# The last tile of a recurrent layer with a coupling network: its attention, its rotation and its store, and the order of the small layers

## The edit

The attention chunks 4 to 7 of the last tile come behind layer 4 of its cycle 1, and so do their two evictions on ScalarE. The rotation of the last tile is taken in two halves (feature chunks 0, 1, 4, 5 and 2, 3, 6, 7), and silu, multiplication, addition and store follow half by half. In every period the layers 2 to 4 of the next tile's cycle 0 stand ahead of those of this tile's cycle 2, on TensorE and ScalarE, with the banks exchanged to match.

```diff
--- before.py
+++ after.py
@@ -100,17 +100,17 @@
             for j in range(4):
                 place(("u", k + 1, j), 2 * j)
                 place(("v", k + 1, j), 2 * j + 1)
-        place(("l2", k, 2, 0), 0)
-        place(("l2", k, 2, 1), 1)
         if k + 1 < NT:
-            place(("l2", k + 1, 0, 0), 2)
-            place(("l2", k + 1, 0, 1), 3)
-        place(("l3", k, 2), 4)
+            place(("l2", k + 1, 0, 0), 0)
+            place(("l2", k + 1, 0, 1), 1)
+        place(("l2", k, 2, 0), 2)
+        place(("l2", k, 2, 1), 3)
         if k + 1 < NT:
-            place(("l3", k + 1, 0), 5)
-        place(("l4", k, 2), 6)
+            place(("l3", k + 1, 0), 4)
+        place(("l3", k, 2), 5)
         if k + 1 < NT:
-            place(("l4", k + 1, 0), 7)
+            place(("l4", k + 1, 0), 6)
+        place(("l4", k, 2), 7)
 
     with ExitStack() as ctx:
         e_ = ctx.enter_context
@@ -332,11 +332,18 @@
                     else:
                         sync.wait_ge(s_out[k % 2], 16 * (k // 2))
                     sync.dma_start(out=xr[k % 2][:], in_=xt[k]).then_inc(s_xr[k % 2], 16)
-                if k >= 1:
+                if k == NT:
+                    for h in range(2):
+                        sync.wait_ge(s_fin, NT + h)
+                        sync.dma_start(
+                            out=yt[NT - 1].rearrange("p (g h f) -> p g h f", g=2, h=2)[:, :, h, :],
+                            in_=xr[(NT - 1) % 2][:].rearrange("p (g h f) -> p g h f", g=2, h=2)[:, :, h, :]
+                        ).then_inc(s_out[(NT - 1) % 2], 16)
+                elif k >= 1:
                     sync.wait_ge(s_fin, k)
                     sync.dma_start(out=yt[k - 1], in_=xr[(k - 1) % 2][:]).then_inc(s_out[(k - 1) % 2], 16)
             sync.wait_ge(s_out[0], 16 * (NT // 2))
-            sync.wait_ge(s_out[1], 16 * (NT // 2))
+            sync.wait_ge(s_out[1], 16 * (NT // 2 + 1))
 
         @block.gpsimd
         def _(pool):
@@ -507,18 +514,20 @@
                     evict(k, 1)
                 gelu_pre(k, 1, 2)
                 gelu_pre(k, 1, 3)
-                if k >= 1:
+                if k >= 1 and k + 1 < NT:
                     evict(k, 2)
-                    if k + 1 < NT:
-                        cast_x(k + 1)
+                    cast_x(k + 1)
                 gelu2(k, 1, 0)
                 gelu2(k, 1, 1)
                 gelu3(k, 1)
-                if k >= 1:
+                if k >= 1 and k + 1 < NT:
                     evict(k, 3)
                 tanh_k(k, 1)
                 if k >= 1:
                     tanh_out(k - 1)
+                if k + 1 == NT:
+                    evict(k, 2)
+                    evict(k, 3)
                 for j in range(4):
                     if k + 1 < NT:
                         gelu_u(k + 1, j)
@@ -527,18 +536,22 @@
                         keep_uv(k + 1, j)
                 if k + 1 < NT:
                     cast_scan(k + 1)
+                    gelu2(k + 1, 0, 0)
+                    gelu2(k + 1, 0, 1)
                 gelu2(k, 2, 0)
                 gelu2(k, 2, 1)
                 if k + 1 < NT:
-                    gelu2(k + 1, 0, 0)
-                    gelu2(k + 1, 0, 1)
+                    gelu3(k + 1, 0)
                 gelu3(k, 2)
                 if k + 1 < NT:
-                    gelu3(k + 1, 0)
+                    tanh_k(k + 1, 0)
                 tanh_k(k, 2)
-                if k + 1 < NT:
-                    tanh_k(k + 1, 0)
-            tanh_out(NT - 1)
+            for h in range(2):
+                act.wait_ge(s_out3, NT + h)
+                if h == 0:
+                    act.wait_ge(s_fin, NT - 1)
+                z, g = [ct(b).rearrange("p (g h d) t -> p g h d t", g=2, h=2)[:, :, h, :, :] for b in (Zb, Gb)]
+                act.activation(out=g, in_=z, func=AF.Silu).then_inc(s_tg, 1)
 
         @block.vector
         def _(dve):
@@ -702,14 +715,16 @@
                         mul(j + 1)
                     add(j)
 
-            def rotate(k):
-                x = xn[k % 3]
+            def coefficients(k):
                 dve.wait_ge(s_tk[2], k + 1)
                 settle(coupling(2))
                 dve.tensor_mul(out=kt[0][:], in0=tk[2][:], in1=be2[:])
                 settle(dve.tensor_mul(out=kt[1][:], in0=tk[2][:], in1=al2[:]))
                 dve.tensor_sub(out=al3[:], in0=al2[:], in1=kt[0][:])
                 settle(dve.tensor_add(out=be3[:], in0=be2[:], in1=kt[1][:]))
+
+            def rotate(k):
+                x = xn[k % 3]
                 dve.tensor_mul(out=ct(Zb), in0=whole(al3), in1=ct(x))
                 dve.wait_ge(s_halo, k + 1)
                 dve.wait_ge(s_cast, k + 1)
@@ -720,6 +735,35 @@
                 dve.tensor_sub(out=ct(Zb)[:, 4:6, :], in0=ct(Zb)[:, 4:6, :], in1=ct(x)[:, 0:2, :])
                 dve.tensor_add(out=ct(Zb)[:, 6:8, :], in0=ct(Zb)[:, 6:8, :],
                                in1=ct(x)[:, 2:4, :]).then_inc(s_out3, 1)
+
+            def rotate_half(k, h):
+
+                x = xn[k % 3]
+                u, w = slice(2 * h, 2 * h + 2), slice(4 + 2 * h, 6 + 2 * h)
+                both = [ct(b).rearrange("p (g h d) t -> p g h d t", g=2, h=2)[:, :, h, :, :] for b in (Zb, x)]
+
+                def four(b):
+                    return b[:].unsqueeze(1).unsqueeze(1).broadcast_to([P, 2, 2, TT])
+
+                dve.tensor_mul(out=both[0], in0=four(al3), in1=both[1])
+                dve.wait_ge(s_halo, k + 1)
+                dve.wait_ge(s_cast, k + 1)
+                dve.tensor_mul(out=both[1], in0=four(be3), in1=both[1]).then_inc(s_zm, 1)
+                dve.wait_ge(s_zm, k + 1 + h)
+                first, second = (ALU.add, ALU.subtract) if h == 0 else (ALU.subtract, ALU.add)
+                dve.tensor_tensor(out=ct(Zb)[:, u, :], in0=ct(Zb)[:, u, :], in1=ct(x)[:, w, :], op=first)
+                dve.tensor_tensor(out=ct(Zb)[:, w, :], in0=ct(Zb)[:, w, :], in1=ct(x)[:, u, :],
+                                  op=second).then_inc(s_out3, 1)
+
+            def finish_half(k, h):
+                dve.wait_ge(s_tg, k + 1 + h)
+                dve.wait_ge(s_ev, 4 * k + 4)
+                g, s, o = [ct(b).rearrange("p (g h d) t -> p g h d t", g=2, h=2)[:, :, h, :, :]
+                           for b in (Gb, sv_[k % 2], xr[k % 2])]
+                dve.tensor_mul(out=g, in0=g, in1=s).then_inc(s_f2, 1)
+                dve.wait_ge(s_f2, k + 1 + h)
+                dve.wait_ge(s_xr[k % 2], 16 * (k // 2 + 1))
+                dve.tensor_add(out=o, in0=g, in1=o).then_inc(s_fin, 1)
 
             def finish(k):
                 dve.wait_ge(s_tg, k + 1)
@@ -778,6 +822,7 @@
             for k in range(NT):
                 cycle1(k)
                 if k >= 1:
+                    coefficients(k - 1)
                     rotate(k - 1)
                 cycle2(k)
                 if k + 1 < NT:
@@ -786,8 +831,11 @@
                     normalise(k + 2)
                 if k >= 1:
                     finish(k - 1)
-            rotate(NT - 1)
-            finish(NT - 1)
+            coefficients(NT - 1)
+            rotate_half(NT - 1, 0)
+            rotate_half(NT - 1, 1)
+            finish_half(NT - 1, 0)
+            finish_half(NT - 1, 1)
 
         @block.tensor
         def _(pe):
@@ -954,30 +1002,37 @@
             attention(0, 7)
 
             for k in range(NT):
-                if k >= 1:
-                    for e in range(6):
+
+                cut = [0, 6, 7, 8] if k + 1 < NT else [0, 4, 4, 4]
+                if k >= 1:
+                    for e in range(cut[0], cut[1]):
                         attention(k, e)
                 layer2(k, 1)
                 if k >= 1:
-                    attention(k, 6)
+                    for e in range(cut[1], cut[2]):
+                        attention(k, e)
                 layer3(k, 1)
                 if k >= 1:
-                    attention(k, 7)
+                    for e in range(cut[2], cut[3]):
+                        attention(k, e)
                 layer4(k, 1)
+                if k >= 1:
+                    for e in range(cut[3], NCH):
+                        attention(k, e)
                 if k + 1 < NT:
                     pe.wait_ge(s_cast, k + 2)
                     for j in range(4):
                         u_net(k + 1, j)
                         v_net(k + 1, j)
+                if k + 1 < NT:
+                    layer2(k + 1, 0)
                 layer2(k, 2)
                 if k + 1 < NT:
-                    layer2(k + 1, 0)
+                    layer3(k + 1, 0)
                 layer3(k, 2)
                 if k + 1 < NT:
-                    layer3(k + 1, 0)
+                    layer4(k + 1, 0)
                 layer4(k, 2)
-                if k + 1 < NT:
-                    layer4(k + 1, 0)
 
     return nc
 
```

## The computation

```python
xn = layernorm(x)                                # over the 1024 features
S  = scan(a * s + (1 - a) * xn)                  # over time
s  = S @ W.T + b + depthwise_conv5(xn) + conv_b  # "attention"
gf = global_net(mean over time of xn)            # one number for a batch row
out = xn
for _ in range(3):                               # three cycles
    h = gelu(out @ w1 + b1)                      # 1024 -> 1024
    h = gelu(h @ w2 + b2)                        # -> 512
    h = gelu(h @ w3 + b3)                        # -> 256
    tf = sigmoid(h @ w4 + b4)                    # -> 1
    coupling = 0.1 + adaptive_range * (0.7 * gf + 0.3 * tf - 0.5) * 2
    out = out + coupling * twist(out)            # [p_r, -p_i, -o_r, o_i]
x = x + s * silu(out)
```

## Where the time went without the edit

| | before |
|---|---|
| median of 3 runs | 795.82 us (795.53 to 905.68) |
| the profiled execution's own time | 794.59 us |
| its span on the slowest core | 793.0 us (the cores: 785.8 to 793.0) |
| TensorE products busy | 684.6 us (86%) |
| VectorE busy | 656.0 us (83%) |
| ScalarE busy | 545.8 us (69%) |
| chain that ended last | PE 78%, DMA 7%, DVE 6%, ACT 4%, issue 4% |
| granted TensorE clock, mean of the slowest core | 0.951 |

### One profiled run, no edit

The page is one execution under the profiler, slowest core; times in us unless marked ns, Lnnn a source line. Parts: engine busy times, 40 slices in busy tenths (PEclk is TensorE's granted clock), DMA queues, the critical chain, the costliest instruction groups (busy, mean ns, idle before and its releaser), DMA issues.

```text
span 793.0 us, 16803 instructions; the slowest of 8 cores (785.8 to 793.0 us)
## 1 busy us (share of the span) xinstructions
PE 684.6 (86%) x6048; PEld 573.8 (72%) x6048; DVE 656.0 (83%) x937; ACT 545.8 (69%) x1083; POOL 44.5 (6%) x83
## 2 busy tenths in 40 slices
PE   0375577999999999999999999999999999999840
PEld 0254254888888888888888888888888888888720
DVE  1796753879999898989898989898989898987865
ACT  0126223769696969787878787878787888878641
POOL 5000000000101010101010101010101010100000
PEclk9978886999999999999999999999999999999955
DMA  8999940003131414141313141314131313121111
GB/s 156 315 288 263 329 144 36 2 1 121 55 121 54 120 55 120 55 120 55 121 54 121 55 121 55 121 54 121 54 111 63 82 67 89 60 107 55 54 53 53
DMA packets 13279, 80.83 MB, mean 102 GB/s; under 512 B 2064, under 2 KB 2064, under 8 KB 4112
## 3 DMA queue, kind: packets, MB, share of 16 engines
q1 hardware_dynamic: 12480, 75.06, 28.6%
q0 software_dynamic: 720, 4.72, 3.7%
HBM read 67.68 MB, written 16.81 MB: 107 GB/s over the span
## 4 chain that ended last, share of the span: by engine, by line
PE 78%; DMA 7%; DVE 6%; ACT 4%; issue 4%; ACTq 0%; DVEq 0%; SPq 0%
PE pb L850 22%; PE pb L880 14%; PE pb L826 13%; PE pb L838 12%; PE pb L883 9%; DMA xr<-x_n 6%; PE pb L860 6%; DVE bnst L564 2%; PE pb L868 2%; DMA Gb<-x_n 1%; ACT h L437 1%; ACT h L424 1%; PE pb L805 1%; DVE Vs L690 0%; ACT h L431 0%
## 5 line engine op out<-in xcount | busy, mean ns | idle before, releaser
L850 PE MATMUL pb<-h,w2b 128*128 128x256 bf16 x1536 | 183.3, 279 | 14.9 <-ACT h L424 13.2
L850 PEld LDWEIGHTS pb<-h,w2b 128*128 128x128 bf16 x1536 | 151.6, 100 | 42.1 <-issue 22.0
L424 ACT ACTIVATE h<-pre,svec_s 128x256 bf16<-128x256 f32 x256 | 115.8, 522 | 43.8 <-DVE pre L669 41.7
L880 PE MATMUL pb<-svb,wtsb 128*128 128x256 bf16 x1024 | 134.5, 275 | 2.0 <-issue 1.8
L826 PE MATMUL pb<-xnb,w1b 128*128 128x256 bf16 x1024 | 126.4, 276 | 0.0
L880 PEld LDWEIGHTS pb<-svb,wtsb 128*128 128x128 bf16 x1024 | 99.6, 98 | 18.0 <-issue 5.9
L826 PEld LDWEIGHTS pb<-xnb,w1b 128*128 128x128 bf16 x1024 | 100.4, 98 | 16.2 <-issue 1.2
L431 ACT ACTIVATE h<-pb,svec_s 128x256 bf16<-128x256 f32 x192 | 78.7, 471 | 38.5 <-PE pb L850 36.6
L883 PE MATMUL pb<-xnb,diag 128*128 128x256 bf16 x640 | 91.9, 274 | 0.0
L838 PE MATMUL pb<-xnb,w1b 128*128 128x256 bf16 x512 | 87.5, 272 | 0.0
L621 DVE TENSOR_TENSOR_SCAN scanb<-a_s,carry,xn 128x256 f32<-128x256 f32 x128 | 83.9, 733 | 0.1
(11 more groups left out here) (108 smaller groups left out, 923.4 us busy)
## 6 DMA issues: line engine op xcount, KB each, us to landing
xn<-x_t SPq DMA_DIRECT2D x16, 1024.0 KB, 6.9
xr<-x_t SPq DMA_DIRECT2D x16, 1024.0 KB, 10.9
y_t<-xr SPq DMA_DIRECT2D x16, 1024.0 KB, 3.9
xr<-x_n SPq DMA_DIRECT2D x7, 1024.0 KB, 21.5
sret<-w_ret_t SPq DMA_DIRECT2D x4, 1024.0 KB, 32.7
MR<-scr_stats SPq DMA_DIRECT2D x14, 256.0 KB, 7.5
Zb<-x_n SPq DMA_DIRECT2D x3, 1024.0 KB, 17.8
Gb<-x_n SPq DMA_DIRECT2D x3, 1024.0 KB, 11.9
```

What stands on the lines that cost most here:

```text
L424: act.activation(out=h1[0][:, 2 * j + m, :], in_=pre[:, n % 4, m, :], func=AF.Gelu, bias=svec[:, SV_B1 + 2 * j + m:SV_B1 + 2 * j + m + 1]) ...
L850: i = pe.matmul(out=bank[:, m * TT:(m + 1) * TT], lhsT=w2b[:, cc, e * P:(e + 1) * P], rhs=h1[c == 0][:, cc, :], start=(cc == 0), stop=(cc ...
L880: pe.matmul(out=o, lhsT=wtsb[:, c, e * P:(e + 1) * P], rhs=svb[:, c, :], start=(c == 0), stop=False)
```

## Timing with the edit

Run time went down by 1.0%.

The kernel after takes 787.7 us (median of 4 runs, 786.87 to 821.22) against 795.67 us before; the ratio is 0.9897, with a 95% interval of 0.9880 to 0.9914.

The account below looks back on a forecast made before the run. TensorE bounds the steady periods, a chain through VectorE, ScalarE and TensorE the last tile. Gains 1.7 + 1.7 + 2.7 + 1.2 = 7.3 us give 788.5 us, range 783.5 to 791.5 us.

Parts of the forecast that it names:

- four terms of the sum: Gains claimed: 1.7 us in the periods, 1.7 us from VectorE's earlier coupling, 2.7 us from rotation halves, 1.2 us from the store.
- this wait and this cure: Second layer's seventh product waits 0.12 us for the third cycle's last gelu; new order closes it, 1.7 us over 14 periods.
- The rotation in halves: Last tile, behind the last coupling: first silu and its table load run beside the second rotation, 2.7 us less.
- The store in halves: End of kernel: the store starts earlier with half of its bytes, 1.2 us of the 4.4 us behind the last pass.
- The attention behind cycle 1: Last tile: four attention chunks fewer in front bring VectorE's second-cycle coupling about 2 us sooner, gain capped at 1.7 us.
- the smaller worry: Last tile: two evictions behind the silu delay the last cycle's gelu; with the 0.5 us stalls, about 799 us.
- The clock behind the moved chunks: Last tile: clock falls again after the moved chunks; 26 products of 5.54 us stay near 0.53 of full clock.
- The 2.7 us set aside: Last tile: some 2.7 us more would go if the clock stayed up; not in the sum.
- The other side: New order costs a 0.5 us stall each period and evictions delay the last gelu: about 799 us; no separate chance given.

## Looking back

### Why the prediction was right

The time was forecast at 788.5 us and is 787.7 us; both the direction and the sum are right. Of the four terms of the sum, one measured as forecast, one was far too small, two too large. That the errors cancel is luck: the mechanisms named for the periods and for the rotation were right, but three of the four sizes were not.

**The main cause** is in the periods: of the two second layers that stand side by side in a period, the one that comes first no longer waits for the last gelu of cycle 2. It lost 0.32 us there in the mean period; periods fell from 40.87 to 40.57 us, 4.2 us over 14 of them, about half of the 8.0 us by which the time fell. The new order alone took the kernel to 0.9924 of the time before, and so nearly did the old order with only that gelu put one place forward on ScalarE (0.9947, the same periods of 40.56 us). The forecast named this wait and this cure, but sized it at 0.12 us a period, 1.7 us in all, from the chain of waits. That chain gave six products 0.66 us of modelled time and only the remainder to the wait. The weight loads, which aren't modelled so, had a hole of 0.37 us at that place; the list of their waits had it as 5.2 us in 13 times. Either would have given some 5 us.

**The rotation in halves** was forecast to bring 2.7 us between the last tanh and the last VectorE pass, since the first silu and its table load run beside the second half of the rotation. It brought 17.72 - 14.84 = 2.88 us, and the same with the halves as the only change.

**The store in halves** was forecast at 1.2 us, as if the time behind the last pass went with the bytes. It brought 0.3 us (4.28 to 3.96 us): in the mean of the cores the last 512 KB landed 3.6 us after their issue where 1024 KB took 3.9. The Trainium skill, on the page "DMA: Bandwidth & Descriptors", section "Anatomy of one DMA", gives a DMA issued through GpSimd a fixed part of about 2.0 us beside its bytes, mostly the confirmation of the write. That there is a large fixed part the traces bear out for these stores, issued by SyncE. As an estimate, the page's fit would take 1.2 us off for half of the bytes; here it was 0.3 us from issue to landing, and the measurement decides.

**The attention behind cycle 1** was forecast at 1.7 us, for VectorE's earlier coupling. The step failed as a gain in time, because the forecast put the clock ahead of that coupling at no loss. The coupling does come 1.9 us sooner (15.3 instead of 17.2 us) where the clock stays up. But the chunks moved had filled TensorE's wait for the gelu of cycle 1, and in the wait that they leave the clock can fall to its lower level, 1.2 GHz: then 26 products take 4.67 us instead of 3.00 us. Moved alone, this happened on all eight cores and the ratio was 1.0009; in two profiled executions of the full change it happened on 3 of 16 cores, which took 57.2 us from the last tile on, against 53.9 us on the other 13 and 55.05 us in the mean with the attention left in its place. In time no gain can be told: on the same chip the full change without this move takes 789.3 us and with it 789.8 us, and repeated executions of the latter lie 2.0 us apart. How far the cores that lost the clock are to blame stays open: in one of the two executions such a core was the slowest, by 0.6 us, in the other the slowest core had kept its clock. That the evictions behind the silu would delay the last cycle's gelu was the smaller worry: the run of gelus began 0.95 us later against the tanh but took 0.75 us less.

**The clock behind the moved chunks** was rightly expected to fall again before the last second layer. It was at 1.00 until the moved products ended and 0.50 when the next came, 3.3 us later; the 26 products took 5.09 us, at 0.58, after 5.54 us at 0.53. The 2.7 us set aside for a clock that stays up did not come.

**The other side**, a stall of 0.5 us in every period from the new order, did not show: the waits at the end of a period, 0.55, 0.26 and 0.28 us over the usual distance of products, are in both traces to within 0.02 us.

### What to carry to other kernels

Where one engine is dense, size a wait on it from start to start of its instructions, or from the holes in its weight loads, and multiply by the periods: a third of a microsecond in each of 14 periods was worth nearly as much as the whole rebuilt end (4.2 and 4.4 us). Before the order of two independent pieces of work is changed, look at which one's input is ready first; a change of one place on the engine that feeds it may do the same. And work taken from in front of a wait to fill a later one leaves the first wait empty: look at what the clock does there on every core, not only on the one shown.

### What the runs showed of the hardware

With equal instructions and equal waits (1.43 and 0.42 us) ahead of them, the same 26 products took 3.00 us on 13 of 16 cores of the full change and 4.66 or 4.67 us on 3; with the attention moved alone they took 4.67 us on all eight cores, and the granted clock fell from 2.4 to 1.2 GHz 8.6 to 9.6 us after the last tile's first product. So neither the instructions nor the length of the wait decides alone.

The records of the granted clock show what sorts the cores. On each core all its steps lie on one raster of equal distances, to within 2 ns, and where the raster stands against the start of the span differs from core to core. Counted from the last tile's first product, the 26 products begin at 8.5 us. The first point of the raster behind that lay at 8.63 to 9.65 us on the 11 cores that lost the clock, and at 9.70 to 10.36 us on the 13 that kept it, without an exception. With the attention moved alone it lay at 8.6 to 9.6 us; the full change, whose 14 shorter periods bring the wait 4.2 us earlier, had it at 9.5 to 10.4 us. Where in the span the last tile begins does not sort them: cores that began it 727 to 734 us into the span are found in both groups. No run moved the wait by itself, so that the raster decides is the reading that fits all 24 cores, and not yet shown by an experiment. The Trainium skill, page "TensorE: Matmul & The Clock Gate", section "What's actually happening", says that the gate watches TensorE on a schedule of its own, which doesn't start anew with a kernel. The raster, with its different place on every core, agrees with that.

The tail behind the last gelu varied with the clock too: in the kernel before it took 8.0 to 8.5 us on the three cores whose clock stayed at the lower level for 10.2 us, into this tail, and 9.5 to 9.7 us on the five on which it stayed there for 13.7 us, with equal instructions. With the new order alone it was mostly 8.1 to 8.2 us.
